# Two attention layers and a routed expert layer on one core: the probabilities' scaling and the second layer's mask on VectorE, the scatters one to a unit

**Trace summary.** One profiled execution on the slowest core, in us unless ns is written; L12 is line 12 of the kernel. 1 busy time (PEld: TensorE's weight loads), 2 busy tenths in 40 slices (PEclk: granted clock), 3 DMA queues, 4 the chain that ended last, 5 costly groups with the idle time before them and its releaser, 6 DMA issues.

```text
span 2037.1 us, 38193 instructions
## 1 busy us (share of the span) xinstructions
PE 1848.6 (91%) x12148; PEld 1406.1 (69%) x12148; DVE 1406.7 (69%) x3638; ACT 1305.7 (64%) x3744; POOL 961.2 (47%) x1132
## 2 busy tenths in 40 slices
PE   4999999999999999999889988999887899999980
PEld 3677777777777666666556655666557799999970
DVE  6988988988886656566546665466554777777756
ACT  3666566656656777777667767677665577777750
POOL 5534534534543443345444543443324555555545
PEclk9999999999999999999989999999999899999995
DMA  3112211311200000000110010000023466555523
GB/s 108 59 57 73 99 58 59 113 58 58 79 27 27 27 27 27 27 27 27 37 37 27 27 37 27 27 27 11 22 104 120 166 217 216 205 195 204 194 94 113
DMA packets 88030, 160.08 MB, mean 79 GB/s; under 512 B 5184, under 2 KB 60992, under 8 KB 87872
## 3 DMA queue, kind: packets, MB, share of 16 engines
q1 hardware_dynamic: 84800, 149.72, 21.5%
q0 software_dynamic: 3072, 8.39, 1.3%
HBM read 127.16 MB, written 30.93 MB: 78 GB/s over the span
## 4 chain that ended last, share of the span: by engine, by line
PE 64%; DVE 15%; ACT 8%; issue 6%; POOL 5%; DMA 1%; POOLq 0%; ACTq 0%; SPq 0%; DVEq 0%
PE bank L913 7%; PE bank L898 7%; PE bank L887 6%; PE bank L1021 4%; PE bank L1023 4%; PE bank L1022 4%; PE bank L908 4%; PE bank L928 3%; PE bank L929 3%; PE bank L930 3%; DVE times_sin L1344 3%; DVE probs L1537 3%; PE bank L837 2%; PE bank L839 2%; PE bank L838 2%
## 5 line engine op out<-in xcount | busy, mean ns | idle before, releaser
L1140 ACT ACTIVATE probs<-bank,negmax 128x128 f32<-128x128 f32 (+3 forms) x768 | 411.2, 535 | 233.2 <-DVE negmax L1361 231.2
L1361 DVE TENSOR_REDUCE negmax<-bank 128x1 f32<-128x128 f32 (+3 forms) x768 | 365.8, 477 | 191.5 <-PE bank L890 171.4
L1151 ACT ACTIVATE probsT<-bank 128x128 f32<-128x128 f32 (+3 forms) x768 | 339.1, 442 | 222.0 <-PE bank L898 218.8
L898 PE MATMUL bank<-identity,probs 128*128 128x128 f32 x1920 | 327.5, 279 | 56.8 <-ACT probsT L1151 29.9
L675 POOL TENSOR_TENSOR w_lo<-w_qkv,w_hi 128x256 fp32r<-128x256 f32 x192 | 162.3, 845 | 372.5 <-ACT w_hi L1079 346.0
L1537 DVE TENSOR_SCALAR probs<-probs,rinv 128x128 f32<-128x128 f32 (+3 forms) x640 | 304.1, 475 | 0.1
L898 PEld LDWEIGHTS bank<-identity,probs 128*128 128x128 f32 x1920 | 215.5, 143 | 120.3 <-issue 61.3
L1021 PE MATMUL bank<-slot_hi,w_hi 128*128 128x256 f32 x736 | 211.1, 287 | 16.1 <-POOL w_lo L746 12.4
L689 POOL TENSOR_TENSOR times_cos<-projected,cosT 128x512 f32<-128x512 f32 x80 | 118.3, 1479 | 227.1 <-ACT projected L1117 225.2
L1023 PE MATMUL bank<-slot_hi,w_lo 128*128 128x256 f32 x736 | 210.1, 286 | 0.0
L1022 PE MATMUL bank<-slot_lo,w_hi 128*128 128x256 f32 x736 | 210.1, 285 | 0.0
(11 more groups left out here) (197 smaller groups left out, 4627.9 us busy)
## 6 DMA issues: line engine op xcount, KB each, us to landing
w_even<-w_in_dram SPq DMA_DIRECT2D x36, 1024.0 KB, 7.1
w_odd<-w_in_dram SPq DMA_DIRECT2D x33, 1024.0 KB, 7.2
slot_rows<-router_T SPq DMA_DIRECT2D x35, 512.0 KB, 5.5
w_qkv<-wa_in_dram SPq DMA_DIRECT2D x16, 768.0 KB, 4.3
w_qkv<-wb_in_dram SPq DMA_DIRECT2D x16, 768.0 KB, 4.3
w_o<-oa_in_dram SPq DMA_DIRECT2D x16, 512.0 KB, 4.4
w_o<-ob_in_dram SPq DMA_DIRECT2D x16, 512.0 KB, 3.9
slot_tok<-slot_rows SPq DMA_DIRECT2D x23, 256.0 KB, 8.3
```

Source lines behind the costliest of these rows:

```text
L898: mm = pe.transpose(turn_bank[unit % N_TURN][:, k * P:(k + 1) * P], probs[:, unit % N_PROB, k * P:(k + 1) * P], identity[:, :])
L1140: act.activation(probs[:, i, 0:w], score_bank[unit % N_SCORE][:, 0:w], ACT.Exp, bias=negmax[:, i:i + 1], accum_out=rowsum[:, i:i + 1]).the ...
L1151: act.activation(probsT[:, j % 2, i, 0:q + 1, q * P:(q + 1) * P], turn_bank[unit % N_TURN][:, 0:(q + 1) * P].rearrange("p (k n) -> p k n", ...
L1361: dve.tensor_reduce(negmax[:, i:i + 1], score_bank[unit % N_SCORE][:, 0:(query_tile(unit) + 1) * P], AX_X, ALU.max, negate=True).then_inc( ...
```

**Timings so far.**

| | us |
|---|---|
| median of 3 runs (2037.27 to 2043.47) | 2039.33 |
| the profiled execution, its own time | 2038.89 |
| its span, first to last instruction | 2037.1 |
| first layer, up to unit 256 | 0 to about 658 |
| second layer, units 256 to 767 | about 658 to 1524 |
| drain and expert blocks | about 1524 to 2037 |

**Computes.**

```
x = x + layernorm(attention_1(layernorm(x)))       # 16 query heads of 128, 4 key heads, rotary, bias
x = x + layernorm(block_2(layernorm(x)))
block_2(x):
    h = x + attention_2(rmsnorm(x))                 # 32 query heads of 64, 8 key heads, no rotary
    return h + moe(rmsnorm(h))                      # 8 experts of 1024, each token goes to its best 2
attention: softmax(q k^T * scale, causal) v, then an output projection
moe: sum over a token's 2 experts of share * (relu(t w1) * (t w3)) w2
```

**Patch.**

- The scaling of the 512-column units of the second layer moves from POOL to DVE. All 768 units are scaled by `normalise` on DVE, in unit order, and PE's `turn` waits on one counter.
- The two mask matmuls of each pair of the second layer go. DVE adds the float32 mask tile to the last 128 columns of the scores, in place in PSUM, by a new instruction a unit (`mask`), which stands in front of `invert`; `maximum` waits for it. The first layer keeps its mask matmul.
- A scatter event now issues one indirect DMA and doesn't wait for it. The 8 of a sequence stand at units 18 to 30 of step 22 (26, 30); those of the last sequence, two at a time, at f = 1 to 4 of expert block 2. POOL's key copy (L705) waits for all that were sent.
- The router's parts stand later (its transposes at units 17 and 19, its ranking in the following step), `split_o` of the second layer at units 19 to 28 of its own step and no longer at units 3 to 7 of the next, and `keep_rows` one step later.

```diff
-NORM_POOL = True
...
-    {0: [("project", 3, 0)], 2: [("project", T_V, 0)], 3: [("split_o", 0, -1)],
-     4: [("turn_v", 0, 0)], 5: [("split_o", 1, -1)], 6: [("split_o", 2, -1)],
-     7: [("split_o", 3, -1), ("values", 3, -1)],
+    {0: [("project", 3, 0)], 2: [("project", T_V, 0)], 4: [("turn_v", 0, 0)], 7: [("values", 3, -1)],
      9: [("project", T_K, 1)], 11: [("output", 0, -1)], 14: [("output", 1, -1)],
-     15: [("values", 0, 0)], 17: [("project", 0, 1)], 21: [("project", 1, 1)], 23: [("values", 1, 0)],
-     26: [("project", 2, 1)], 31: [("values", 2, 0)]},
+     15: [("values", 0, 0)], 17: [("project", 0, 1)], 19: [("split_o", 0, 0)], 20: [("split_o", 1, 0)],
+     21: [("project", 1, 1)], 23: [("values", 1, 0)], 25: [("split_o", 2, 0)], 26: [("project", 2, 1)],
+     28: [("split_o", 3, 0)], 31: [("values", 2, 0)]},
...
-                 *spread("keep_rows", 2, (24, 25, 27, 28)))
+                 *spread("keep_rows", 3, (10, 12, 13, 14)))
...
-         *spread("route_rows", 1, (6, 7, 8, 9)), ("route_turn", 1, 10, 0), ("route_turn", 1, 12, 1),
-         ("logits", 1, 17), ("route_logits", 1, 18), ("route_exp", 1, 19), *spread("route_top", 1, (20, 21, 22, 24)),
-         ("ranks", 1, 26), *spread("route_slots", 1, (27, 28, 29)), ("scatter", 2, 4, 0), ("scatter", 3, 4, 1))
-TABLE_EARLY = spread("table_early", 2, (1, 2, 3, 6))
+         *spread("route_rows", 1, (6, 8, 10, 12)), ("route_turn", 1, 17, 0), ("route_turn", 1, 19, 1),
+         ("logits", 1, 25), ("route_logits", 1, 27), ("route_exp", 1, 29), *spread("route_top", 2, (1, 3, 5, 6)),
+         ("ranks", 2, 10), *spread("route_slots", 2, (12, 13, 15)),
+         *spread("scatter", 2, (18, 21, 22, 24, 26, 27, 29, 30)))
+TABLE_EARLY = spread("table_early", 2, (17, 18, 20, 21))
...
-              ("ranks", 1, 6), *spread("route_slots", 1, (7, 8, 9)), ("scatter", 2, 2, 0), ("scatter", 2, 4, 1),
+              ("ranks", 1, 6), *spread("route_slots", 1, (7, 8, 9)), *spread("scatter", 2, (1, 1, 2, 2, 3, 3, 4, 4)),
...
-                if normalised[0]:
-                    pool.wait_ge(pool_norm_ready, normalised[0])
+                for b in range(B):
+                    if sent[b]:
+                        pool.wait_ge(scattered[b], 16 * sent[b])
...
-                              k_both[rows, step % 2, j // 2, 0:w], start=True, stop=False)
-                for i in range(2):
-                    pe.matmul(score_bank[(unit + i) % N_SCORE][:, q * P:w], identity_b[:, :], causal_b[:, :],
-                              start=False, stop=True).then_inc(scores_ready, 1)
+                              k_both[rows, step % 2, j // 2, 0:w], start=True, stop=True).then_inc(scores_ready, 1)
...
-                pe.wait_ge(pool_norm_ready if on_pool(unit) else norm_ready, scaled_until(unit))
+                pe.wait_ge(norm_ready, unit + 1)
...
+            def mask(unit):
+                w = (query_tile(unit) + 1) * P
+                dve.wait_ge(scores_ready, unit + 1)
+                corner = score_bank[unit % N_SCORE][:, w - P:w]
+                dve.tensor_tensor(corner, corner, causal[:, :], ALU.add).then_inc(scores_masked, 1)
+                masked[0] += 1
...
             def maximum(unit):
                 i = unit % N_PROB
-                dve.wait_ge(scores_ready, unit + 1)
+                if layer(place_of(unit)[0]) == 1:
+                    dve.wait_ge(scores_masked, masked[0])
+                else:
+                    dve.wait_ge(scores_ready, unit + 1)
...
+                if start_of(FIRST) <= n < ALL_UNITS:
+                    mask(n)
                 if 0 <= back < ALL_UNITS:
                     invert(back)
                 if n < ALL_UNITS:
                     maximum(n)
-                if 0 <= back < ALL_UNITS and not on_pool(back):
+                if 0 <= back < ALL_UNITS:
                     normalise(back)
```

More of the change, by code:

```diff
@@ L97, in query_tile @@
     return Q_ORDER[u % QT] if layer(step) == 0 else Q_ORDER[u // 2 % QT]
[L100 to L107, removed]
 OWN = (
@@ L116 @@
      15: [("values", 1, 0)]},
-    {0: [("project", 3, 0)], 2: [("project", T_V, 0)], 3: [("split_o", 0, -1)],
-     4: [("turn_v", 0, 0)], 5: [("split_o", 1, -1)], 6: [("split_o", 2, -1)],
-     7: [("split_o", 3, -1), ("values", 3, -1)],
+    {0: [("project", 3, 0)], 2: [("project", T_V, 0)], 4: [("turn_v", 0, 0)], 7: [("values", 3, -1)],
      9: [("project", T_K, 1)], 11: [("output", 0, -1)], 14: [("output", 1, -1)],
-     15: [("values", 0, 0)], 17: [("project", 0, 1)], 21: [("project", 1, 1)], 23: [("values", 1, 0)],
-     26: [("project", 2, 1)], 31: [("values", 2, 0)]},
-)
-JOIN = {3: [("split_o", 0, -1), ("values", 2, -1)], 4: [], 5: [("split_o", 1, -1), ("turn_v", 0, 0)]}
+     15: [("values", 0, 0)], 17: [("project", 0, 1)], 19: [("split_o", 0, 0)], 20: [("split_o", 1, 0)],
+     21: [("project", 1, 1)], 23: [("values", 1, 0)], 25: [("split_o", 2, 0)], 26: [("project", 2, 1)],
+     28: [("split_o", 3, 0)], 31: [("values", 2, 0)]},
+)
+JOIN = {3: [("split_o", 0, -1), ("values", 2, -1)], 4: [], 5: [("split_o", 1, -1), ("turn_v", 0, 0)],
+        6: [("split_o", 2, -1)], 7: [("split_o", 3, -1), ("values", 3, -1)]}
 def spread(kind, step, units):
@@ L425, in program @@
         scores_ready = sem("scores_ready")
+        scores_masked = sem("scores_masked")
         max_ready = sem("max_ready")
@@ L429, in program @@
         norm_ready = sem("norm_ready")
-        pool_norm_ready = sem("pool_norm_ready")
         pt_psum_ready = sem("pt_psum_ready")
@@ L709, in take_projected, with scatter @@
                 pool.wait_ge(k_ready, step + 1)
[L711 to L722, removed]
+            sent = [0] * B
+            def scatter(b, which):
+                if b == 0 and which == 0:
                     pool.wait_ge(rows_cleared, 16 * len(CLEARS))
                 pool.wait_ge(slots_ready, TOPK * (b + 1))
[L725 to L731, removed]
+                tile, n = which // TOPK, which % TOPK
+                i = b * QT + tile
+                pool.indirect_dma_start(out=slot_rows, out_offset=bass.IndirectOffsetOnAxis(
+                    ap=slot_of[n][:, i:i + 1], axis=0), in_=rtok[:, tile, :], in_offset=None)\
+                    .then_inc(scattered[b], 16)
+                sent[b] += 1
             def route(n):
@@ L757, in _ @@
             for n in range(LAST_SLOT):
-                back = n - 3
-                if 0 <= back < ALL_UNITS and on_pool(back):
-                    normalise(back)
                 for kind, which, of in EVENTS.get(n, []):
@@ L1356, in rotate @@
                         .then_inc(q_ready if t < T_K else k_ready, 1)
+            masked = [0]
+            def mask(unit):
[4 more added lines that the diff above has]
+                masked[0] += 1
             def maximum(unit):
                 i = unit % N_PROB
-                dve.wait_ge(scores_ready, unit + 1)
+                if layer(place_of(unit)[0]) == 1:
+                    dve.wait_ge(scores_masked, masked[0])
+                else:
+                    dve.wait_ge(scores_ready, unit + 1)
                 dve.tensor_reduce(negmax[:, i:i + 1], score_bank[unit % N_SCORE][:, 0:(query_tile(unit) + 1) * P],
```

**Predicted.** PE was taken to set most of the second layer's time, with DVE seeming to have room. Terms summed 36 + 21 - 16 + 6 + 3 = 50 us off 2038.9, giving 1989 us, own range 1963 to 2010.

**After the run.** Faster: a run takes 1.7% less time than it did.

The changed kernel takes 2006.36 us, the median of 4 runs (2003.47 to 2007.39); the kernel before took 2038.84 beside it. The ratio is 0.9833, 95% interval 0.9817 to 0.985: 34 us by the ratio, 32 by the medians, where 50 were forecast. The direction is as predicted, the size is two thirds of it, and the terms behind it are partly other ones.

The account below looks back on a forecast made before the run.

Parts of the forecast that it names:

- Scatter and scaling apart: Second layer's six scatter steps: with no scaling behind scatters on POOL and no awaited landings, 36 us gained (25 to 41).
- rival D: Something PE needs still stands behind the scatters (keys, weight parts), so the 36 us stay: 2025 us; chance 0.06.
- The mask: Second layer: dropping PE's mask matmuls gains 21 us; latency from DVE's mask on the remaining third of pairs costs 16.
- The wide scaling on DVE: Second layer: 128 scalings add 60 us to DVE, hidden in its waits for PE, so nothing charged in the sum.
- Moved events: Second layer: weight rounding leaving the chain gains 6 us (0 to 14); router parts, `keep_rows` and table taken at 0.
- Expert block 2: PE's 12.4 us wait for weight parts behind scatters on POOL: 3 us gained, between 7 and -2.
- B: Second layer: DVE becomes a second bound, not driven above the first layer's 86%: 2013 us; chance 0.20.
- C: Second layer: the ring of four score banks sets the pace, 256 pairs costing 107 us: slower, 2101 us; chance 0.10.
- E: Every mask matmul is time gained (31 us), no latency is paid, rounding leaves the chain: 1950 us; chance 0.12.
- The marks set beforehand: Signs: no PE wait for POOL's scaling, scatter steps like twins, clock 1.00, DVE 82 to 89%, masks near 285 ns.

Follow-up runs that it names:

- a2: Kernel before with only the scatters spread one to a unit and not awaited, the key copy waiting for landings: 2001.20 us, ratio 0.9824.
- a1: Kernel before with only the wide scaling moved from POOL to DVE; scatters and mask as before: 2013.29 us, ratio 0.9879.
- a4: Changed kernel with the second layer's mask back on PE: 1990.12 us, ratio 0.9771 to the kernel before.
- b4: Changed kernel with the second layer's mask left out altogether, the maximum waiting for the scores: 1981.32 us, ratio 0.9722 to the kernel before.
- a3: Kernel before with only the second layer's mask moved to DVE; scaling and scatters as before: 2055.61 us, ratio 1.0085.
- f1: Changed kernel with only the wide scaling back on POOL, mask still on DVE: 2015.96 us, ratio 0.9911 to the kernel before.
- a5: Changed kernel with the mask back on PE and the wide scaling back on POOL, leaving spread scatters and moved events: 2001.76 us, ratio 0.9824 to the kernel before.
- d1: a4 with the output weights' rounding and splitting back at units 3 to 7 of the next step: 1996.94 us, ratio 0.9811 to the kernel before.
- e1: c2 with the router and the table back at their old units: 1982.47 us, ratio 0.9726 to the kernel before.
- b2: Changed kernel with only the router's parts and the table back at their old units: 2008.15 us, ratio 0.9857 to the kernel before.
- c2: a4 with the last sequence's scatters one at a place, later in expert blocks 2 and 3: 1987.40 us, ratio 0.9754 to the kernel before.
- b3: Changed kernel with the mask added twice on DVE, the second addition waiting for the first: 2077.73 us, ratio 1.0194 to the kernel before.

**Why the prediction was right, and where it was wrong.**

**Scatter and scaling apart: right.** 36 us were forecast, a2 gained 36. No landing is awaited by anything that PE needs soon, and rival D (the stall only moves) is out. The reason given was half the story: the term needs only that the scatters are spread and not awaited, not the scaling's move, and a1 shows that the move without the spread leaves part of the stall.

**The mask: wrong in sign, and here the prediction failed.** The step was "I count two thirds of the pairs as PE's, 21 us" against "In the remaining third of the pairs, about 80, I charge 0.2: 16 us". Measured, PE's mask matmuls cost 10 us and DVE's mask 23, so the net is 13 lost instead of 5 gained.

On PE's side, even in the undisturbed step 23 only 0.89 us of the 16 x 0.12 = 1.9 comes back from a4 to b4. PE's recorded busy time falls there by 1.18 (48.51 to 47.33), so the 0.12, read from one pair, was too high a price, and 0.3 us more became idle time.

On DVE's side the charge was spread evenly over pairs, from ACT's share as seen in whole-layer waits. In truth step 23 pays 0.9 and steps 18, 22, 26 and 30 pay 2.6 to 5.7 (the change against b4). The sentence "What hides it is time in which DVE waits for PE's scores" took that time as one pool for the layer. By steps it differs: 32 masks take 9.4 us (32 x 293 ns), and in a4 DVE waits for PE's scores 9.8 us in step 23, but 7.8 in step 18, 4.5 in 22 and 26 and 4.2 in 30. Nor did the mask's charge have a term for the granted clock, which fell in three of these steps.

That the mask's move to DVE causes the loss is shown by a3, a4 and f1, and b4 prices both sides. That it is its place, in one queue between the scores and the exponential, where each instruction and each wait of the norms and the router now pushes a mask and a maximum, is argued from the chain and the waits. For it speaks that from a5 to a4 DVE got 60 us of scaling, which stands behind the maximum, and steps 18, 22, 26 and 30 lost nothing, though POOL's release may have helped them; no run gave the mask another place. How much norms and router each add stays open: step 18, with a norm and no router work, pays 2.3 here and 3.7 in f1, but only 0.4 in a3 against the kernel before, where steps 17, 21 and 26 pay 3.9, 2.4 and 5.0.

**The wide scaling on DVE: taken at nothing, gained 11.** It lies beside DVE's waits as the forecast said, but POOL's release was worth something that I gave no price: the direct waits that a5 still has, and shorter scalings in part (their shares were not separated). From a5 to a4 the 384-wide scaling went from 534 to 423 ns; the mask, with one input in SBUF, took 268 to 300 ns over all 512 here and 266 to 300 in f1, where POOL does the wide scaling. The Trainium skill (SBUF — State Buffer, "Who interferes with whom") has DVE and GpSimd contend where a DVE instruction uses the port pair that they share, and not for one with at most one SBUF input outside the two-port modes; the mask's rows and the 384-wide scaling agree with it, the 256-wide one (428 to 445 ns) shows no gain. I had noted that rule and left the sum as it was.

**Moved events: 6 forecast, 0 measured** (a2 to a5). The rounding's move gave 7 to 8 (d1), near the forecast's 6; the rest, router parts, table and `keep_rows`, taken at 0, seems to have taken it back, which e1 makes likely, while b2, the router's move back in the change itself, gained nothing.

**Expert block 2: 3 forecast, the wait didn't change** (12.4 to 12.1 us). The scatters still stand ahead of the weight parts on POOL, whether landings are awaited or not, and c2 shows DVE's gating next behind it.

**The rivals.** The time lies between the forecast's 1989 and B's 2013. B's consequence, DVE as a second bound, is there in some steps; its mechanism, a ceiling of 86% for the layer, isn't, as f1 loses as much at 76% and b3 reaches 92%. C, the ring of score banks, did not decide: in the whole run PE's scores (L867) waited 1.3 us for ACT to free a bank, and most of the mask's loss is gathered in four steps and not spread over the pairs. E is out, as PE's mask gives 10 and not 31. The marks set beforehand held for PE's wait, for steps 19 and 23, both prices and the scores' wait; DVE's load stayed just under its mark (81% against 82 to 89), and the mark for steps with a scatter failed in step 22 (57.21 beside 54.46, clock 0.94). The errors, mask 18 too good, moved events 6, expert block 3, against scaling 11 too bad, add to the 16 between 34 and 50. That the time came out inside the forecast's 1963 to 2010 is in part luck: without the 11 us that had no price it would have been about 2017.

**What to carry to other kernels.**

Part a change before judging it: one part, the unawaited and spread scatters, was worth as much as the whole (36 us and 34). An engine that stands between two others in every unit has no room just because it is idle a fifth of the layer; look at the steps where its other work stands, since a cheap operation moved into its queue is paid there, and paid again where the granted clock then falls. And the start-to-start distance of one pair was no price for the matmuls on a busy PE: under half of it came back (0.9 of 1.9 us in step 23).

**What was not expected of the hardware.**

- In-place addition in PSUM, 128 x 128 float32: 268 to 300 ns over 512 instructions, and 261 to 300 (a3) and 266 to 300 (f1) beside a POOL that does the wide scaling; 0.21 to 0.30 us of it on the path.
- A bf16 mask matmul has a mean recorded length of 219 to 225 ns and pushed the next start by 0.06 us in the pair of the earlier trace rows; leaving it out was worth about 0.03 in an undisturbed step (0.89 us over 32).
- An indirect DMA of 128 rows occupied POOL 963 to 1319 ns in the changed kernel, median 987; spread one to a unit and not awaited, it did not show in the steps' lengths of a2 (step 22 53.82 us, step 18 54.37).
- In steps with stalls the granted clock was lower (0.94 in step 22 of the changed kernel, 1.00 in a4's step 22), so a stall cost more than its own length. In the same instructions 0.03 of granted clock went with 1.5 to 1.7 us of a step: step 25 of a4 and c2 (55.51 at 0.97, 53.98 at 1.00), step 18 of the change and b2 (54.46 at 0.97, 56.16 at 0.94).
- At the lower of the clock's two levels (1.2 and 2.4 GHz) the output projection's 128x256 matmuls started 0.21 us apart (step 22 of the kernel before), at the upper one 0.12 (step 24): 1.8 times, not quite double.
